# Interleaving the first two tiles and rewriting the MLP end of an eight-core CIN recommender kernel

## The edit

At the start the steps of tiles 0 and 1 alternate (tile 0 piece 0, tile 1 piece 0, tile 0 piece 1, ...). The first two of them stand between the transposes of slab 0's second half and its layer 1. The rounding of filter 1 is spread over the first ten steps, and slab 1's field transposes, products, transposes, copies and layer 1 move to later steps. At the end, step 255 is done in two halves in two banks; GpSimd's first addition of tile 30 stands ahead of its work on tile 29; the second MLP layer is computed with batch rows on the partitions (its bias enters by a product with the identity), the third is VectorE's multiply with a sum along the row, and a 32 by 32 transpose gives four rows that are stored.

```diff
-FIRST_ROLES = ["ADADAADA", "ADADADAD", "ADADADAD", "ADADAADA"]
+FIRST_ROLES = ["ADADAADA", "AADADADA", "ADADADAD", "ADADAADA"]
...
+def taken_in_order():
+    side_by_side = [(tile, k) for k in range(TILE_STEPS) for tile in range(TILES // 2)]
+    return side_by_side + [(tile, k) for tile in range(TILES // 2, ALL_TILES) for k in range(TILE_STEPS)]
...
 EARLY_LEAD = {
-    1: LEAD | {"x0": [27], "multiply": [27, 25, 23, 21, 19], "copy": [24, 22, 20, 18, 16],
-               "transpose": [22, 20, 18, 17, 15], "layer 1": [13, 12, 11, 10, 9], "finish": [7], "low": [6],
+    1: LEAD | {"x0": [22], "multiply": [22, 20, 18, 17, 14], "copy": [18, 17, 16, 14, 13],
+               "transpose": [16, 13, 11, 10, 8], "layer 1": [7, 6, 5, 4, 3], "finish": [4], "low": [3],
                "sum": [-17], "pairs": [], "last high": [], "last low": []},
-    EARLY: LEAD | {"pairs": [42, 39, 36, 33, 29], "last high": [27], "last low": [25],
+    EARLY: LEAD | {"pairs": [35, 33, 31, 28, 25], "last high": [23], "last low": [21],
                    "multiply": [], "copy": [], "transpose": []},
...
-FIRST_SUM_AT = 9
+FIRST_SUM_AT = 20
...
-W1_HIGH = [0, 2, 4, 6]
-W1_HIGH_AT = {0: 6, 2: 7}
-W1_LOW = [2, 4, 6]
-W1_LOW_AT = {1: [6], 3: [7]}
-W0_LAST_AT = 3
-W0_HIGH_AT, W0_LOW_AT = 8, 17
+EARLY_STEPS = 2
+FIRST_SPLIT_AT = 5
+FIRST_BANK = 4
+W1_HIGH_AT = {1: [2, 3], 2: [4], 3: [5], 4: [6], 7: [7]}
+W1_LOW_AT = {1: [2, 3], 3: [4], 5: [5], 8: [6], 9: [7]}
+W0_LAST_AT = 17
+W0_HIGH_AT, W0_LOW_AT = 22, 25
+LAST_STEP = SLABS * STEPS - 1
+LAST_BANKS = [5, 0]
...
             turn_half(0)
             copy_half(0)
+            low_w1(0)
             turn_half(1)
-            for k in range(W1_LOW[0]):
-                low_w1(k)
+            split_first(0)
             copy_half(1)
-            split_first(0)
-            for k in range(W1_LOW[0], W1_LOW[1]):
-                low_w1(k)
-            split_first(1)
-            for k in range(W1_LOW[1], W1_LOW[2]):
-                low_w1(k)
+            low_w1(1)
...
                 if half == 0:
                     pe.wait_ge(w0_ready, 2)
+                else:
+                    for s in range(EARLY_STEPS):
+                        layer2(0, s)
                 for t in range(CHUNKS):
                     first_layer1(half, t)
...
             def add_up_last():
 
+                add_first(BY_DMA)
                 add_rest(BY_DMA - 1)
-                for i in range(additions(BY_DMA)):
+                for i in range(1, additions(BY_DMA) + 1):
                     add_product(BY_DMA, i)
...
+            def last_in_halves(hi, lo):
+                for half in range(HALVES):
+                    if half == 1:
+                        who, count = bank_taken(SLABS * STEPS - MIX_BANKS)
+                        pe.wait_ge(prods_done if who == "A" else macs_done, count)
+                    bank = half_of_last(half)
+                    first = (TILE_STEPS - 1) * STEP_COLS + half * TWO * UNITS
+                    cols = slice(first, first + TWO * UNITS)
+                    nc.tensor.matmul(bank, hi, w1_hi[:, cols], start=True, stop=False)
+                    nc.tensor.matmul(bank, hi, w1_lo[:, cols], start=False, stop=False)
+                    nc.tensor.matmul(bank, lo, w1_hi[:, cols], start=False, stop=True).then_inc(mix_done, 1)
...
+            begin_mlp1(1)
+            begin_mlp1(2)
+            pe.wait_ge(prods_done, all_prods(LAST_TILE))
+            sum_slots(len(a_steps(LAST_TILE)) - 1, 0, GROUP, True)
+            nc.tensor.matmul(rows2, ident[:], second_rows[:, 0, :], start=True, stop=False)
+            pe.wait_ge(macs_done, all_macs(LAST_TILE))
+            sum_slots(0, 0, GROUP, False)
+            pe.wait_ge(last_folded, 4)
+            nc.tensor.matmul(layer1_ps[:, 0:UNITS], ident[:], cur2[:, LAST_TILE % 2, :],
+                             start=False, stop=True).then_inc(last_summed, 1)
+            begin_mlp1(3)
             sum_layer2(GROUPS - 1)
+            begin_mlp1(0)
             pe.wait_ge(sum2_ready, 1)
...
-            for c in range(HID2 // P):
-                for i in range(HID1 // P):
-                    if c == 0:
-                        pe.wait_ge(h1_scalar if i % 2 == 0 else h1_vector, i // 2 + 1)
-                    op = nc.tensor.matmul(mlp_bank(HID1 // P + c)[:, 0:ROWS], top2[:, i, c * P:(c + 1) * P], h1[:, i, :],
-                                          start=(i == 0), stop=(i == HID1 // P - 1))
+            for i in range(HID1 // P):
+                pe.wait_ge(h1_scalar if i % 2 == 0 else h1_vector, i // 2 + 1)
+                op = nc.tensor.matmul(rows2, h1[:, i, :], top2[:, i, :], start=False, stop=(i == HID1 // P - 1))
...
+            nc.vector.scalar_tensor_tensor(h2[:], mlp_bank(HID1 // P)[:, 0:HID2], 0.0, second_rows[:, 1, :],
+                                           ALU.max, ALU.mult, accum_out=y_column[:, 0:1]).then_inc(y_summed, 1)
+            dve.wait_ge(y_summed, 1)
+            nc.vector.transpose(y_row[:], y_column[:]).then_inc(y_ready, 1)
...
-            sp.dma_start(out, y_sb[:]).then_inc(stored, 16)
+            sp.dma_start(out, y_row[0:P:Y_SIDE, :]).then_inc(stored, 16)
```

More of the change, by code:

```diff
@@ L62 @@
 HALF_SLOTS = 2
-PADDED = 4
+PADDED = 5
+Y_SIDE = 32
 def roles(tile):
@@ L76, in d_steps, with prods_with, macs_with, all_prods @@
     return [k for k, r in enumerate(roles(tile)) if r == "D"]
[L79 to L86, removed]
+def taken_in_order():
+    side_by_side = [(tile, k) for k in range(TILE_STEPS) for tile in range(TILES // 2)]
+    return side_by_side + [(tile, k) for tile in range(TILES // 2, ALL_TILES) for k in range(TILE_STEPS)]
+ORDER = taken_in_order()
+SCALAR_ORDER = [(tile, k) for tile, k in ORDER if roles(tile)[k] == "A"]
+VECTOR_ORDER = [(tile, k) for tile, k in ORDER if roles(tile)[k] == "D"]
+def prods_with(tile, i):
+    return SCALAR_ORDER.index((tile, a_steps(tile)[i])) + 1
+def macs_with(tile, i):
+    return (VECTOR_ORDER.index((tile, d_steps(tile)[i])) + 1) * GROUP
+def all_prods(tile):
+    return prods_with(tile, -1)
+def all_macs(tile):
+    return macs_with(tile, -1)
 def additions(tile):
     products = len(a_steps(tile))
-    return products - HALF_SLOTS - 1 if tile < BY_DMA else products - 1
+    return products - HALF_SLOTS - 1 if tile < BY_DMA else products - 2
 def sums_before(tile):
@@ L243, in bank_taken, with build_program @@
 def bank_taken(step):
-    tile, k = divmod(step, TILE_STEPS)
+    tile, k = ORDER[step]
     if k in a_steps(tile):
-        return "A", prods_before(tile) + a_steps(tile).index(k) + 1
-    return "D", macs_before(tile) + (d_steps(tile).index(k) + 1) * GROUP
-def build_program(nc, dense_t, ids_t, table, folds_in, tails_in, last_folds_in, w1_in, small_in,
+        return "A", prods_with(tile, a_steps(tile).index(k))
+    return "D", macs_with(tile, d_steps(tile).index(k))
+def build_program(nc, dense_t, ids_t, table, folds_in, tails_in, last_folds_in, w1_in, small_in, second_in,
                   top1_in, top1_d_in, top2_in, out):
@@ L386, in by_row, with bank_of, half_of_last @@
             return ap.rearrange("p (b j d) -> p b j d", j=TILES, d=TILE_DIM)
+        def bank_of(step):
+            return mix[(step + FIRST_BANK) % MIX_BANKS]
         def mlp_bank(c):
-            return mix[(SLABS * STEPS + c) % MIX_BANKS]
+            return bank_of(SLABS * STEPS + c)
+        def half_of_last(part):
+            return mlp_bank(LAST_BANKS[part])[:, 0:TWO * UNITS]
         def half_cols(half):
@@ L514, in add_product, with add_first @@
                 total = part[:, tile % 2, :]
-                if i == 0:
-                    wait(pool, folds_done, 2 * (tile - 2) + 1)
+                if i == 1:
+                    pool.wait_ge(first_added, 1)
                 else:
-                    pool.wait_ge(sums_done, sums_before(tile) + i)
+                    pool.wait_ge(sums_done, sums_before(tile) + i - 1)
                 if i + 2 < products:
-                    pool.wait_ge(prods_done, prods_before(tile) + i + 3)
-                    nc.gpsimd.tensor_tensor(total, mine[1] if i == 0 else total, mine[i + 2],
+                    pool.wait_ge(prods_done, prods_with(tile, i + 2))
+                    nc.gpsimd.tensor_tensor(total, total, mine[i + 2],
                                             ALU.add).then_inc(sums_done, 1)
                 else:
-                    pool.wait_ge(macs_done, macs_before(tile + 1))
+                    pool.wait_ge(macs_done, all_macs(tile))
                     nc.gpsimd.tensor_tensor(total, total, mine[0], ALU.add).then_inc(sums_done, 1)
+            def add_first(tile):
+                mine = [prod[:, tile % PROD_TILES, a, :] for a in range(1, 3)]
+                pool.wait_ge(folds_done, 2 * (tile - 2) + 1)
+                pool.wait_ge(prods_done, prods_with(tile, 2))
+                nc.gpsimd.tensor_tensor(part[:, tile % 2, :], mine[0], mine[1], ALU.add).then_inc(first_added, 1)
             def fold(tile, i):
@@ L543, in add_slots @@
```

(92 more changed lines are left out.)

49 lines of the change are left out of this document (18 added, 31 removed).

## The program it belongs to

```python
e = jnp.stack([tbl_f[ids[:, f]] for f in range(32)], axis=1)      # (1024, 32 fields, 32 dims)
x0 = prev = e
for W in (filter_0, filter_1):                                    # 32*32 -> 128, then 32*128 -> 128
    z = jnp.einsum('bhd,bmd->bhmd', x0, prev).reshape(b, h * m, d)
    prev = relu(jnp.einsum('bpd,pn->bnd', z, W[0]))
    outs.append(prev)
z = jnp.sum(jnp.concatenate(outs, axis=1), axis=-1)               # (1024, 256)
h = jnp.concatenate([z, dense_ctx], axis=1)                       # (1024, 272)
h = jnp.maximum(h @ W_top1 + b_top1, 0.0)                         # 512
h = jnp.maximum(h @ W_top2 + b_top2, 0.0)                         # 256
y = h @ W_top3                                                    # 1
```

## Where the time went without the edit

| | |
|---|---|
| time, median of 3 (range) | 241.42 us (241.27 to 242.05) |
| profiled execution, its own time | 240.64 us |
| its span, slowest core (all cores) | 238.7 us (236.1 to 238.7) |
| granted TensorE clock, every core | 1.0 |
| busy, TensorE matmul | 231.4 us, 97% |
| busy, VectorE | 185.0 us, 78% |
| busy, ScalarE | 176.2 us, 74% |
| busy, GpSimd | 164.5 us, 69% |
| chain that ended last | PE 81%, DVE 7%, DMA 5%, ACT 3%, issue 2%, POOL 1% |

### One profiled run, no edit

The page is one execution under the profiler, slowest core; times in us unless marked ns, Lnnn a source line. Parts: engine busy times, 40 slices in busy tenths (PEclk is TensorE's granted clock), DMA queues, the critical chain, the costliest instruction groups (busy, mean ns, idle before and its releaser), DMA issues.

```text
span 238.7 us, 3885 instructions; the slowest of 8 cores (236.1 to 238.7 us)
## 1 busy us (share of the span) xinstructions
PE 231.4 (97%) x1016; PEld 179.5 (75%) x1016; DVE 185.0 (78%) x593; ACT 176.2 (74%) x611; POOL 164.5 (69%) x176
## 2 busy tenths in 40 slices
PE   7997999999999999999999999999999999999996
PEld 7974776777776777876788778877787778888885
DVE  2777986799499867999596986979696729698971
ACT  2358983896697768995799669986899579988622
POOL 4546578488795987899878775586729672968740
PEclk9999999999999999999999999999999999999999
DMA  3494089489893699558755697454406533455200
GB/s 94 101 209 117 16 175 223 103 164 251 196 233 80 130 258 294 98 111 195 210 93 103 143 224 196 77 99 89 87 13 121 99 67 61 88 97 112 56 3 0
DMA packets 13672, 30.36 MB, mean 127 GB/s; under 512 B 2273, under 2 KB 4354, under 8 KB 13650
## 3 DMA queue, kind: packets, MB, share of 16 engines
q0 software_dynamic: 5344, 16.26, 37.1%
q1 hardware_dynamic: 8306, 13.86, 20.2%
HBM read 13.59 MB, written 0.79 MB: 60 GB/s over the span
## 4 chain that ended last, share of the span: by engine, by line
PE 81%; DVE 7%; DMA 5%; ACT 3%; issue 2%; POOL 1%; SPq 0%; DVEq 0%
PE mix L993 23%; PE mix L995 22%; PE mix L994 22%; PE layer_ps L972 9%; DVE prod L808 4%; DMA prod<-in_w 3%; PE layer_ps L964 2%; ACT prod L628 2%; DVE pairs L757 2%; DMA land<-in_table,idx 1%; POOL land L505 1%; PE layer_ps L946 1%; DMA ids_sb<-in_ids_t 1%; PE mix L1084 1%; PE mix L1037 1%
## 5 line engine op out<-in xcount | busy, mean ns | idle before, releaser
L628 ACT ACTIVATE prod<-mix,x 128x128 f32<-128x128 f32 x420 | 116.4, 387 | 29.6 <-PE mix L995 28.4
L808 DVE SCALAR_TENSOR_TENSOR prod<-mix,x,prod 128x128 f32<-128x128 f32 x348 | 95.1, 341 | 28.4 <-ACT prod L628 19.3
L993 PE MATMUL mix<-w_hi,cur_hi 128*128 128x512 f32 x256 | 113.8, 444 | 2.6 <-DVE w_lo L709 2.1
L995 PE MATMUL mix<-w_hi,cur_lo 128*128 128x512 f32 x256 | 100.2, 391 | 0.0
L994 PE MATMUL mix<-w_lo,cur_hi 128*128 128x512 f32 x256 | 100.2, 391 | 0.0
L993 PEld LDWEIGHTS mix<-w_hi,cur_hi 128*128 128x128 f32 x256 | 48.1, 188 | 21.3 <-issue 5.8
L994 PEld LDWEIGHTS mix<-w_lo,cur_hi 128*128 128x128 f32 x256 | 48.2, 188 | 15.4 <-issue 7.0
L995 PEld LDWEIGHTS mix<-w_hi,cur_lo 128*128 128x128 f32 x256 | 48.0, 188 | 10.5
L546 POOL DMA_DIRECT2D prod<-prod x30 | 28.0, 932 | 33.6 <-DVE prod L808 25.7
L555 POOL TENSOR_TENSOR part<-prod 128x512 f32<-128x512 f32 x30 | 47.6, 1586 | 5.0 <-DMA prod<-prod 5.0
L628 ACT ACTIVATE prod<-mix,x_twice 128x128 f32<-128x128 f32 x144 | 40.1, 397 | 11.0 <-PE mix L995 10.8
(11 more groups left out here) (84 smaller groups left out, 128.8 us busy)
## 6 DMA issues: line engine op xcount, KB each, us to landing
prod<-prod POOLq DMA_DIRECT2D x30, 512.0 KB, 5.1
window<-fields_scratch SPq DMA_DIRECT2D x24, 256.0 KB, 5.8
prod<-in_w SPq DMA_DIRECT2D x4, 512.0 KB, 5.9
base<-fields_scratch SPq DMA_DIRECT2D x6, 256.0 KB, 4.1
top<-in_top SPq DMA_DIRECT2D x2, 512.0 KB, 8.8
fields_scratch<-land SPq DMA_DIRECT2D x12, 64.0 KB
base_last<-fields_scratch SPq DMA_DIRECT2D x9, 64.0 KB, 3.4
window_last<-fields_scratch SPq DMA_DIRECT2D x9, 64.0 KB, 2.4
```

Of the source, the lines that this page charges most:

```text
L628: op = nc.scalar.activation(prod[:, tile % PROD_TILES, i, cols], mix[(n * STEPS + s) % MIX_BANKS][:, cols], ACT.Copy, scale=scale_of(n, j, h))
L808: nc.vector.scalar_tensor_tensor(so_far, mix[(n * STEPS + s) % MIX_BANKS][:, cols], scale_of(n, j, h), so_far, ALU.mult, ALU.add).then_inc ...
L993: nc.tensor.matmul(bank[:], hi, w1_hi[:, cols], start=True, stop=False)
L995: nc.tensor.matmul(bank[:], lo, w1_hi[:, cols], start=False, stop=True).then_inc(mix_done, 1)
```

## Expected

The prediction took TensorE being fed too slowly at the start and a serial chain at the end as the bounds. Its terms, 1.6 + 0.4 + 0.4 = 2.4 us off 241.4, gave 239.0 us, range 237.4 to 240.9.

## Timing with the edit

Run time went down by 1.1%.

The changed kernel takes 238.97 us (median of 5, 238.85 to 239.63) against 241.42 us (241.11 to 242.05) for the kernel before: ratio 0.9894, 95% interval 0.9873 to 0.9916. The profiled execution took 238.97 us, the span of its slowest core is 236.7 us, the cores lie between 234.5 and 236.7, and the granted clock is 0.999 or 1.0 on every core of that execution. Executions that fell in a slower state of the chip are left out of all medians and ratios: one of ten of the kernel with the later table alone (272.66 us), one of four with the old leads (270.70) and one of seven with one product moved (257.74).

The account below looks back on a forecast made before the run.

Parts of the forecast that it names:

- The start is fed too slowly: Steps 1 to 7: TensorE took 6.96 us for six steps of 0.69 us each, so 2.8 us went idle.
- Interleaving halves the pace at which pieces are needed, and the later table empties the full stretch: Start: each rounded piece serves two tiles; slab 1's work moves behind step 10, from the full 19–25 us to open 34–47.
- 1.6 us won at the start: First mixing steps: half to two thirds of TensorE's 2.8 us idle time taken as won, 1.6 us.
- Nothing is charged for the low half ahead of the second half's transposes: Start: one low half stands ahead of these transposes; no cost, because two mixing steps fill TensorE meanwhile.
- 0.4 us from GpSimd's new order and the halved last step: End: tile 30's sum in an idle wait shortens VectorE's first fold; halving starts products sooner; 0.4 us together, an estimate.
- 0.4 us from the row-wise MLP: End: second layer's start to the end of the copy goes from 3.09 us to about 2.7, 0.4 less.
- The case against: Slab 1's start: TensorE may wait there by the 1.6 us won and 1.8 more, ending about 242.4 us; slower 0.06.
- The sum: Whole kernel: 1.6 + 0.4 + 0.4 = 2.4 us off 241.4, giving 239.0 us.

Follow-up runs that it names:

- the later table alone: Kernel before plus the changed end and only the later steps for slab 1's and slab 2's preparation and the first sum: 240.51 us, ratio 0.9994.
- the old leads: Changed kernel with only the old steps for slab 1's and slab 2's preparation put back, tiles 0 and 1 still alternating: 243.36 us, ratio 1.0132.
- one product moved: Changed kernel with slab 3's second pair product at step 53 instead of step 50: 238.97 us, ratio 0.9915.
- interleaving with the old table: Changed kernel with slab 0's side work and slab 1's and slab 2's preparation at old steps, filter 1's rounding still spread: 242.52 us, ratio 1.0048.

## Afterwards

### Why the prediction was right, and where its sum was off

The forecast was 239.0 us, faster; measured were 238.97 us at first and 239.12 us later, against 241.42 and 241.21 us before. The main cause is that TensorE hardly waits any more while it goes through the first steps: on the median core step 8 begins at 22.23 us instead of 25.16 and slab 1 (step 32) at 46.48 us instead of 48.70, and 1.47 us of that lasts to the end of the mixing. It takes both halves of the new start. The new start alone, with the old end, took 239.91 us, the new end alone 240.58 us and the later table with the new end 240.51 us, all beside 240.70 us for the kernel before on that chip; interleaving with the old table took 242.52 us beside 241.21, slower than the kernel before (ratio 1.0048).

**The start is fed too slowly.** Right. Before, six steps took 6.96 us where 4.14 would do; now six steps (2 to 8) take 4.31, and TensorE is busy for 16.00 of the 16 us from 16 to 32 on the slowest core.

**Interleaving halves the pace at which pieces are needed, and the later table empties the full stretch.** Right as a pair; the prediction named both without saying that each depends on the other. Interleaving spreads filter 1's rounding up to step 9, over slab 1's products and copies as the old table has them. With the old table VectorE was busy in all of the 8.00 us from 24 to 32 and TensorE in 6.44, and steps 8 to 32 took 27.0 us, against 24.2 in the changed kernel. Without interleaving the pieces still come one for each step: step 8 stayed at 24.27 us (24.21 with the old table), and steps 8 to 32 took 24.1 us instead of 23.6. The later table is no gain there by itself; it makes room for the interleaving.

**1.6 us won at the start.** Right in size (1.47 us at step 254), by another sum, which is luck. The prediction took half to two thirds of 2.8 us of idle time. In fact 2.9 us were won by step 8, nearly all of the idle time and more; 0.7 us of it was given back by step 32 and 0.8 us at steps 56 to 58, and the prediction saw neither loss. At steps 56 to 58 VectorE's product of two SBUF tiles for slab 3 took 2.19 us instead of 0.68, held behind a GpSimd addition that began 0.07 us before it. With that product three steps later the two steps took 1.50 us instead of 2.35 on the median core, yet the measured time was the same (238.97 and 239.12 us, intervals of 0.5%): whether removing this one meeting is worth anything stays open.

**Nothing is charged for the low half ahead of the second half's transposes.** TensorE stood idle for 0.41 us there until VectorE's products came, before the first mixing step could fill in, so the reason given does not hold. The charge of nothing came out about right all the same: a wait of 0.52 us that the kernel before had on its slowest core in the second half's layer 1 is gone. That the low half is what delayed the products is argued from its place in VectorE's order; no run moved it.

**0.4 us from GpSimd's new order and the halved last step.** Right: VectorE's last product is done 0.23 us sooner after the start of step 255, the second fold 0.56 us sooner, and 0.48 us is left where the second MLP layer starts (6.83 to 6.35), since TensorE's own sums and the first layer's products then stand in the way. What the prediction did not see is that this term depends on the start. With the new start and the old end VectorE's first fold was held for 1.32 us, and from step 255 to the end it took 12.09 us, against 11.55 before and 11.19 with the new end. So the end is worth 0.36 us with the old start and 0.90 us with the new one. That is 0.54 us of the about 1.2 us by which the whole (ratio 0.9894 and 0.9911) gains more than the start alone (0.9966) and the end alone (0.9997) together; the rest, which is not clear of the intervals, stays open.

**0.4 us from the row-wise MLP.** This term missed, by the store. What the prediction counted came as forecast: on the slowest cores, from the second layer's start to the last result in SBUF, 3.09 us became 2.63 (forecast 2.7), and to the issue of the store 3.17 became 2.81 on the median core. But from the issue to the end of the span 2.03 us pass instead of 1.55, a term the prediction did not have. The issue of the store of four short rows took 0.60 us; of one row, 0.27. From the timeline of the kernel before:

```profile
237.09 0.27 SPq L499 DMA_DIRECT2D out_y<-y_sb  x1
```

and of the changed kernel:

```profile
234.71 0.60 SPq L533 DMA_DIRECT2D out_y<-y_row  x1
```

The row-wise form as a whole cost 0.12 us in the traces. No run has the row-wise form alone.

**The case against.** Slab 1's layer 1 ends three steps before slab 1 begins; the fear was a wait there of 3.4 us in all. In the changed kernel's first profile no core's TensorE waits for slab 1's low half; in its second two of eight do, for 0.3 and 0.4 us. With the old table, which ends layer 1 nine steps ahead, four of eight waited, for 1.1 to 1.9 us; when filter 0's low half stood right in front of it, the slowest core waited 2.8 us. What stood beside it in VectorE's queue mattered more than the lead.

**The sum.** In spans (median core) the terms are 1.47 + 0.48 + 0.36 − 0.48 = 1.83 us. The time moved by 2.45 us, between 2.0 and 3.1 by the interval, and by 2.09 us in the second measurement. The time is that of the slowest core, and the prediction had no term for that. Before, the slowest core's span was 1.7 us longer than the median core's on one chip and 1.8 us on another (means over the executions); in the changed kernel and with the new start alone it was 1.1 to 1.3 us longer. That is 0.5 to 0.7 us that the median core does not show. With the old start the slowest core was mostly one whose clock had fallen for part of the execution (17 of 25 executions of the kernel before on one chip), and with the new start alone no core had such a fall in ten executions. Against it stands 0.2 us: with the old start the time is 2.0 us longer than the slowest core's span, with the new start 2.2 us, for a reason no run shows. So 239.0 was met a little more closely than its sum deserved.

### What to carry to other kernels

When the order of the main work is changed so that one resource is needed at half the pace, the work that pays for it gets spread over a longer stretch; look at what already stands there and move it too, and measure both halves together, as each alone may be worth nothing or less. Before placing a VectorE operation with two SBUF inputs beside a busy GpSimd, look where GpSimd's additions fall: a meeting costs the rest of the addition, and a change at the start of the program can move such meetings, to its very end. When the time is that of the slowest of several cores, compare the slowest with the median: a change can win in the distance between them. When the layout of the output changes, count the store as part of the chain.

### What the runs showed of the hardware

- VectorE's operations on two SBUF tiles were held until GpSimd's addition of two SBUF tiles had ended: 128x512 products ended 0.55 us after it (65.73 + 2.19 against 65.66 + 1.71) and took 0.68 us when nothing was in the way, the 128x256 fold 0.28 us after it (227.49 + 1.32 against 227.26 + 1.27). Over the nine traces, 415 of the 128x512 products took over 1 us and had a GpSimd operation on SBUF tiles end within them; every one ended 0.55 or 0.56 us after it. The Trainium skill, "SBUF — State Buffer", section "SBUF: two separate sides", states that VectorE and GpSimd share one pair of ports under an exclusive lock, that VectorE needs it with two SBUF inputs against a GpSimd operation that reads SBUF, and that the one that starts second "fully blocks". The trace agrees that the operation is not slowed in proportion but finishes a fixed time after the other. 48 of the 415 products are recorded as starting before the GpSimd operation, by up to 1.1 us, and were held all the same; in each of the 48 GpSimd was issuing a DMA when the product started.
- The issue of GpSimd's accumulating DMA (prod<-prod) seems to hold these products too: the other 18 that took over 1 us (1.03 to 1.76) had no such operation end within them, and every one ended 0.23 to 0.28 us after that issue did, as one on core 7 of the changed kernel (65.42 + 1.30, the issue 65.46 + 1.00). No run was made to test it.
- After a stretch in which TensorE waited, its granted clock fell on some cores. On one core of the kernel with the old start and the new end it was 0.58 in the 4 us after an 8 us stretch with 6.37 us busy, while three others with 6.02 to 6.26 us busy in that stretch kept 1.00. After a wait of 2.8 us, with the old leads put back, mixing products took 0.43 us instead of 0.23 for about 3 us, and five of eight cores of that execution show such a fall near 50 us. So a wait can cost more than its own length.
